# A vision tower's patch stage: the last inverse ahead of three weight copies, and unread products on TensorE at the stage's end

## The edit

Three edits. On ScalarE the `invert` of the last tile (31) moves from the beginning of step TILES+3 to the end of step TILES+2, behind `final` and ahead of the three copies of quads 2, 3 and 4. On TensorE seven products that nobody reads, of 128 x 128 by 128 x 256 in float32, follow the last four quads of transposes; they go to the bank `ao`. In the next stage two more such products follow the small product that spreads the maximum of x, into the last bank of `prod`.

```diff
@@ patch_phase, TensorE, beside(t, place)
                 if (t, place) in quads:
                     turn_weights(nc, pe, keep, raw, quads[t, place], (xq, pj), ffn_turned, ffn_kept)
+                if t == TILES + 3 and place == "end":
+                    unread_products(nc, ao, identity[:, :], w_out[:, 0], 7)
@@ patch_phase, ScalarE, step(t, i, s, has, late)
                 if has(2):
                     spread_v(t - 2, s)
-                if has(4):
+                last_sooner = isinstance(t, int) and t == TILES + 3
+                if has(4) and not last_sooner:
                     invert(t - 4, s)
                 if has(1):
                     keep_xT(t - 1, 1 - s)
@@
                 if has(5):
                     final(t - 5, 1 - s)
+                if isinstance(t, int) and t == TILES + 2:
+                    invert(t - 3, 1 - s)
                 beside(t, "end")
@@ gate_up_phase, TensorE
             pe.wait_ge(row_ready, 2)
             pe.matmul(turned[:, 1, 0:1], row[0:1, 0:P], row[0:1, P:P + 1], start=True, stop=True).then_inc(x_top_spread, 1)
+            unread_products(nc, prod[:, FC - 1], keep["identity"][:, :], w_gate[:, 0, 0:D], 2)
```

## The computation

```python
def patch_and_attention(x, W, b, Wq, Wk, Wv, Wo):
    h = patches(x) @ W.T + b                      # 64 images x 64 tokens x 256
    q, k, v = norm_and_project(h)                 # 16 heads, 4 of k and v
    p = softmax(rope(q) @ rope(k).T / 16)
    return h + (p @ v) @ Wo

def act_qdq(x):                                   # one scale for the whole tensor
    scale = max(max(abs(x)) / 32767, 1e-12)
    return clip(round(x / scale), -32768, 32767) * scale

def ffn(x, w_gate, w_up, w_down):                 # weights: 4 bits in blocks of 32
    x = act_qdq(x)
    up = act_qdq(x @ lpbq_dequant(w_up).T)
    gate = act_qdq(x @ lpbq_dequant(w_gate).T)
    ...
```

## Baseline

| what | us |
|---|---|
| median of 3 runs | 1176.4 |
| lowest, highest | 1174.45, 1177.21 |
| profiled execution: its own time, its span | 1178.19, 1176.4 |
| TensorE busy in the span | 1060.5 (90%) |
| VectorE busy | 948.1 (81%) |
| ScalarE busy | 763.5 (65%) |
| GpSimd busy | 355.4 (30%) |
| mean granted TensorE clock | 0.962 of full |

### Profiler output for the unedited kernel

One profiled execution on the slowest core, in us unless ns is written; L12 is line 12 of the kernel. 1 busy time (PEld: TensorE's weight loads), 2 busy tenths in 40 slices (PEclk: granted clock), 3 DMA queues, 4 the chain that ended last, 5 costly groups with the idle time before them and its releaser, 6 DMA issues. The chain is left out here.

```text
span 1176.4 us, 29626 instructions
## 1 busy us (share of the span) xinstructions
PE 1060.5 (90%) x8293; PEld 728.8 (62%) x8293; DVE 948.1 (81%) x2999; ACT 763.5 (65%) x1930; POOL 355.4 (30%) x1154
## 2 busy tenths in 40 slices
PE   7999999998799999305999999999999998899998
PEld 5667777775444444104787555555555555799997
DVE  3999898987477699897545799999999997777774
ACT  2777787777343599894432778778777778444442
POOL 1145556552000000000002434444445543443340
PEclk9999999999799999757999999999999999899999
DMA  5111111100000046582000100000000000000000
GB/s 215 55 43 54 41 53 40 53 27 1 1 0 0 34 172 211 179 254 75 1 0 1 45 1 0 0 0 2 3 1 0 0 0 2 11 28 23 26 27 32
DMA packets 24013, 50.22 MB, mean 43 GB/s; under 512 B 3569, under 2 KB 8977, under 8 KB 23953
## 3 DMA queue, kind: packets, MB, share of 16 engines
q1 hardware_dynamic: 23664, 48.72, 12.6%
q10 hardware_dynamic: 288, 0.79, 0.2%
HBM read 32.72 MB, written 16.78 MB: 42 GB/s over the span
## 5 line engine op out<-in xcount | busy, mean ns | idle before, releaser
L1202 PE MATMUL layer_pj<-ffn_gate,layer_xT 128*128 128x384 f32 x256 | 99.7, 512 | 1.4 <-ACT layer_xT L1278 1.4
L362 PE MATMUL patch_hy<-patch_w_patch,patch_patches 128*128 128x256 f32 x384 | 90.3, 386 | 4.3 <-DMA patch_patches<-in_patches 3.6
L1589 PE MATMUL wide_prod<-x_all,ffn_gate 128*128 (+1 forms) x192 | 85.5, 602 | 0.7 <-ACT x_all L1622 0.7
L1589 PE MATMUL wide_prod<-x_all,ffn_up 128*128 (+1 forms) x192 | 82.6, 592 | 0.0
L362 PEld LDWEIGHTS patch_hy<-patch_w_patch,patch_patches 128*128 128x128 f32 x384 | 71.6, 193 | 14.5 <-DMA patch_patches<-in_patches 5.9
L1944 PE MATMUL down_out<-ffn_down,x_all 128*128 128x256 f32 x312 | 70.9, 389 | 4.3 <-ACT x_all L1928 4.1
L1284 ACT ACTIVATE layer_probs<-layer_sc 128x512 f32<-128x512 f32 x128 | 69.5, 595 | 1.9 <-PE layer_sc L1224 0.4
L1944 PEld LDWEIGHTS down_out<-ffn_down,x_all 128*128 128x128 f32 x312 | 59.3, 194 | 15.7 <-ACT x_all L1928 5.4
L1378 POOL TENSOR_TENSOR layer_sumsq<-layer_sumsq,layer_half_eps 128x20 f32<-128x20 f32 x64 | 17.8, 278 | 160.4 <-ACT layer_guess L1321 160.4
L1589 PEld LDWEIGHTS wide_prod<-x_all,ffn_up 128*128 128x128 f32 x192 | 36.5, 190 | 45.9 <-issue 44.2
L1628 ACT COPY gate<-wide_prod 128x512 f32 (+1 forms) x48 | 28.1, 585 | 56.1 <-PE wide_prod L1589 56.1
(11 more groups left out here) (286 smaller groups left out, 3101.1 us busy)
## 6 DMA issues: line engine op xcount, KB each, us to landing
up_rows_dram<-wide_magic_x SPq DMA_DIRECT2D x48, 256.0 KB, 2.0
x_all<-up_rows_dram SPq DMA_DIRECT2D x24, 512.0 KB, 4.4
patch_patches<-in_patches SPq DMA_DIRECT2D x31, 384.0 KB, 3.0
out<-experts_result SPq DMA_DIRECT2D x32, 128.0 KB, 1.7
patch_w_patch<-in_w_patch ACTq DMA_DIRECT2D x2, 384.0 KB, 4.9
patch_ffn_raw<-in_ffn_gate SPq DMA_DIRECT2D x1, 768.0 KB, 7.1
patch_ffn_raw<-in_ffn_up SPq DMA_DIRECT2D x1, 768.0 KB, 8.4
patch_ffn_raw<-in_ffn_down SPq DMA_DIRECT2D x1, 768.0 KB, 9.8
```

What stands on the lines that cost most here:

```text
L362: mm = pe.matmul(hy[:, 0:D], patches[:, s, c], w_patch[:, c], start=c == 0, stop=c == PC - 1)
L1202: mm = pe.matmul(pj[:, 0:QKV], xT[:, s, c], w_qkv[late][:, c], start=c == 0, stop=c == KC - 1)
L1589: mm = pe.matmul(prod[:, oc], w[:, c, oc * P:(oc + 1) * P], x_all[:, bass.ds(g * TPG, TPG), c * P:(c + 1) * P], start=c == 0, stop=c == KC ...
```

## Expected

At the end of the patch stage a chain across engines bounds the kernel, the late inverse costing a wait and half speed. The gain of 3.9 + 1.7 = 5.6 us stays to the end: 1170.8 us, range 1168.0 to 1174.3.

## On the chip

The edit hardly moved the run time (-0.37%).

The changed kernel took 1170.53 us (median of 8 runs, 1169.48 to 1172.44), against 1174.18 us for the kernel before in its 8 runs (1173.48 to 1177.21). The ratio is 0.9963, with a 95% interval of 0.9949 to 0.9976: 4.3 us faster, between 2.8 and 6.0. The predicted time was 1170.8 us, with a range from 1168.0 to 1174.3. Of the eleven runs of the kernel that has the unread products but not the moved inverse, one took 1307.7 us at a granted clock of 0.806, a slow state of the chip; it is counted in that kernel's median and in none of the ratios.

A forecast was written before the change was run, and what follows sets the result against it.

The forecast's parts named there:

- This step: End of patch stage: inverse ahead of the copies closes TensorE's 2.8 us gap, keeping full clock; about 3.9 us gained.
- The term that was wrong: Patch stage's end: seven unread products, 7 x 0.24 = 1.7 us beside ScalarE's last work, hold back the end hardly at all.
- The second term: First gate products and transposes ahead: unread products shorten idle time, avoiding the second clock drop; 2.4 us, of which 1.7 counted.
- The feared other side: Clock falls at about 294.9 us anyhow, slow unread products hold back first transposes, gain used up: 1177.5 us; chance of slower 0.03.

## Looking back

### Why the prediction was right, and where two of its terms were wrong

**The main cause.** The kernel became faster because the last tile's inverse no longer waits behind three copies of weights on ScalarE. With that edit alone the kernel was 4.5 us faster (ratio 0.9962, interval 0.9945 to 0.9979), as much as the full change in two measurements (0.9963 and 0.9957). In the trace TensorE's pause ahead of the last output products shrinks from 2.79 to 0.27 us, the clock there reads 1.00 where it was 0.50, the products take 1.13 us in place of 2.07, and the last maximum of x comes 4.5 us earlier, counted from the first transposes of weights. This step was forecast with the right mechanism, at 3.9 us. Of the 4.5 us, 2.35 are the earlier start of the output products, for which 2.3 were forecast. The other 2.18 come between that start and the last maximum (6.85 us before, 4.67 after), where the forecast gave the full clock 1.6.

**The term that was wrong.** The change adds seven products that nobody reads at the end of the stage. The prediction priced one of them at 0.24 us and had the seven end beside ScalarE's last work, with hardly any cost. The price fits the row "1.89 us, x8" of the kernel before read as eight products; but the row counts instructions, and its eight are the two of each of four float32 products. Seven took 3.19 us, 14 instructions. All engines leave the stage together, so VectorE waited 1.70 us for TensorE where it had waited 0.31, and the next stage began 1.4 us later than it could. With four products in place of seven that wait was 0.40 us. The Trainium skill's page "FP8 and Floating Point Precision", section "TensorE Precision Notes", says that true float32 takes 4 passes through the array. The trace shows two instructions of 0.23 us for a product of 256 columns; how many passes one instruction stands for, no run here shows.

**The second term was mis-sized the other way.** Before, the clock fell a second time at the start of the next stage. For its staying up there, with the unread products in the pauses, the prediction counted 1.7 us, out of 2.4 that it found at full clock. The full 2.48 us came: from the next stage's first reduction to its maximum over all products of the gate (a reduction on GpSimd) it was 97.91 us before, and 95.43 or 95.44 in every trace in which the clock held there (the changed kernel twice, four products in place of seven at the stage's end, the unread products with the inverse left in its old place). The three terms as forecast, 3.9 + 0 + 1.7 = 5.6 us, and as traced, 4.5 - 1.4 + 2.5 = 5.6 us, agree in the sum because the misses cancel.

**What the unread products are worth.** In the four traces with products in both places, at the stage's end and behind the spread of the maximum, the clock held through the first gate products; in the four without one group or both it fell. With the inverse moved, the stretch from the last maximum to the gate's maximum took 97.54 us with both, 99.08 with neither, 99.21 with the seven alone and 98.94 with the two alone. With four at the stage's end and the two behind the spread it took 96.25. The kernel before, which has neither group, took 98.64. So the nine are worth 1.1 to 1.5 us net in the traces, and with four in place of the seven they would be worth 1.3 us more. These are single traces except for the full change, and the whole times don't resolve 1.5 us: the kernel with the inverse alone and the full change have overlapping intervals. Whether the products help the median is therefore not shown.

**The size of the whole.** The measured gain, 4.3 us (2.8 to 6.0) and 5.1 us again, includes the forecast 5.6. The predicted time 1170.8 us lies within 0.3 us of the measured 1170.53, but it started from 1176.4 us, the median of three runs; with eight runs the kernel before stood at 1174.18, from which the same sum gives 1168.6. That closeness is luck.

**The feared other side** was that the clock would fall ahead of the last output products anyhow, with all the gain used up, at 1177.5 us. In none of the six traces with the moved inverse did it fall between the last output products and the last maximum. In one of them it fell earlier, at 290 us, and the last maximum came 1.6 us later than in the others. The forecast had not weighed such a drop, and it can happen with or without the change: with the unread products but the inverse left in its old place the clock fell at 288.4 us. In that trace it was back at 1.00 in the pause of 2.79 us, and the output products behind the pause took 1.13 us; it fell again at 298.6 us. So the pause does not bring the drop at a fixed place, and what the clock adds to the gain of the moved inverse is read from few traces.

### What to carry to other kernels

When the transposes and copies that fill a drain share an engine with the chain that ends it, put the chain first. Here copies that nobody needed yet held back a short inverse by 2.4 us, and the last output products and transposes ran at half clock behind TensorE's pause. Unread work in front of a common exit of all engines must end before the slowest real work does; price it by instructions in the trace, not by calls in the source, and see in the first wait behind the exit who is waited for.

### What the runs showed of the hardware that was not expected

The clock falls in different places in executions of the same instructions. At 18 to 22 us it read 0.56 and 0.59 in the profile before and 1.00 in the profile after, in code that the change doesn't touch, and the first transposes of weights started anywhere from 282.39 to 285.84 us in the eight profiles. Equal pauses did not bring equal drops: with the unread products alone the clock fell at 288.4 us, behind pauses of 1.26 and 0.56 us, and the kernel before had the same two pauses (1.25 and 0.56 us), with the same instructions, and kept the full clock there. The Trainium skill's page "TensorE: Matmul & The Clock Gate", section "What's actually happening", says that the gate's activity window runs freely and does not restart with the kernel; the traces agree in that the fall differs between executions, and no run here shows its cause.

With one group of unread products or none the clock fell at a different place in each trace. With the seven but not the two it fell at about 303.8 us, between the first transposes of x and the first gate products. With the two but not the seven it fell at about 301 us, in the midst of the two. With neither and the inverse moved it fell at about 299.1 us, during the transposes, and in the kernel before at about 305.0 us, ahead of them. Each of these is one trace, so how far the place follows from the products and how far from the execution is open.
